# Calls of TensorE, ScalarE and VectorE in a new sequence in a four-stage graph network

### Which function is being tuned?

```python
x = layernorm(x + L0(x, adj))   # Xw = x@Wv+bv; transition = row-normalized adj*exp(leaky_relu(si+sj+ab))
                                # relu(sum over k=0..2 of T^k x @ Wk[k] + bk[k])
x = layernorm(x + L1(x, adj))   # 8 heads: Xp = x@Wp+bp, Xc = Xp@C^T
                                # relu(tanh(adj * Xc Xp^T) @ Xp)
x = layernorm(x + L2(x, adj))   # q,k,v of x; w = softmax over nodes of sum(q.k * adj)/8; w * v
x = layernorm(x + L3(x, adj))   # three adj @ (x@W) + b, relu after the first two
```

### Which lines change?

No instruction's shape or operands change. `load_bias` and `load_c` are made functions, the loop over late weights and the loop over stores are written out, in the same order as before. TensorE, ScalarE and VectorE get their calls in a new order. Among them: the second group of 6 warm matmuls moves ahead of the first product, the third ahead of the second chunk's products; ScalarE's `start` (an exponential on one column, L869) moves from the beginning to the middle; the split of weight section 5 moves back. GpSimd's list stays. The hunks left out move calls in the same way, by one to a few places.

```diff
@@ -317,6 +317,19 @@
                 a, b = sections[n]
                 sp.dma_start(w_raw[:, a:b], wraw[:, a - C * 2:b - C * 2]).then_inc(w_loaded[n], 16)
 
+            def load_bias():
+
+                sp.wait_ge(bias_zeroed, 1)
+                for p0 in (0, DH):
+                    sp.dma_start(bias_raw[p0:p0 + 3, :], bk).then_inc(bias_loaded, 16)
+
+            def load_c():
+
+                sp.wait_ge(c_zeroed, 1)
+                for q in range(QH):
+                    r = DH * q
+                    sp.dma_start(c_t[r:r + DH, :, r:r + DH], cT[q]).then_inc(c_loaded, 16)
+
             for c in range(C):
                 sp.dma_start(l0.xa_t[:, c], xT[0][:, c]).then_inc(xt0_loaded[c], 16)
             for c in range(C):
@@ -326,10 +339,7 @@
             load_weights(2)
             load_adj(l0)
             load_xt(l2)
-
-            sp.wait_ge(bias_zeroed, 1)
-            for p0 in (0, DH):
-                sp.dma_start(bias_raw[p0:p0 + 3, :], bk).then_inc(bias_loaded, 16)
+            load_bias()
             load_adj(l1)
             load_x(l0)
             load_xt(l3)
@@ -337,17 +347,17 @@
             load_x(l1)
             load_weights(3)
             load_adj(l3)
-            sp.wait_ge(c_zeroed, 1)
-            for q in range(QH):
-                r = DH * q
-                sp.dma_start(c_t[r:r + DH, :, r:r + DH], cT[q]).then_inc(c_loaded, 16)
+            load_c()
             load_x(l2)
             load_x(l3)
-            for n in range(4, len(sections)):
-                load_weights(n)
-            for t in lanes:
-                store(t)
-
+            load_weights(4)
+            load_weights(5)
+            load_weights(6)
+            load_weights(7)
+            store(l0)
+            store(l1)
+            store(l2)
+            store(l3)
             sp.wait_ge(stored, 16 * LANES * G)
 
         @block.tensor
...
@@ -672,55 +682,55 @@
 
 
             warm(WARM[0])
+            warm(WARM[1])
             has_weights(0, 0)
             a_xw1(l0, 0, [0])
             a_xw1(l0, 1, [0])
-            warm(WARM[1])
+            warm(WARM[2])
             has_weights(0)
             a_xw1(l0, 0, [1])
             a_xw1(l0, 1, [1])
             start()
             start_bias()
-            warm(WARM[2])
             has_weights(1)
             a_y2(l0, 0)
             a_y2(l0, 1)
-            a_y2(l1, 0)
             has_consts()
             a_xw1(l1, 0)
+            a_xw1(l1, 1)
             has_weights(2)
             a_si(l0)
+            a_y2(l1, 0)
             a_y2(l1, 1)
-            a_xw1(l1, 1)
             has_bias_rows()
             a_xw0(l0, 0)
+            a_si(l1)
             a_rsum(l0)
+            a_xw0(l0, 1)
+            a_rt(l0)
             a_xw0(l1, 0)
-            a_rt(l0)
-            a_xw0(l0, 1)
-            a_si(l1)
             a_y2(l2, 0)
...
@@ -770,12 +780,12 @@
             a_xht(l2, 1)
             b_qkv(l1, 1)
             a_xh(l2)
+            c_ak(l1)
             a_xht(l3, 0)
             a_xht(l3, 1)
             a_xh(l3)
-            c_ak(l1)
+            c_wt(l1)
             c_ax(l0)
-            c_wt(l1)
             b_x2t(l2)
...
@@ -961,15 +971,14 @@
 
 
             load_first()
-            start()
+            xa_hi(l0, [0])
             split_weights(0, 0)
-            xa_hi(l0, [0])
             xa_hi(l0, [1])
             split_weights(0, 1)
             split_weights(1, 0)
             split_weights(1, 1)
+            split_weights(1, 2)
             xa_hi(l1)
-            split_weights(1, 2)
             split_weights(2)
             a_y2(l0)
             xa_hi(l2)
@@ -980,37 +989,37 @@
...
@@ -1022,44 +1031,45 @@
             c_exp(l0)
             a_xht(l2)
             a_tanh(l3, 1)
+            b_qk(l1)
             a_xht(l3)
-            b_qk(l1)
             c_ax_hi(l0)
+            c_exp(l1)
             b_x2_hi(l2)
-            c_exp(l1)
+            start()
             c_h(l0, 1)
             c_h_hi(l0, 1)
             b_qk(l2)
             b_x2_hi(l3)
...
@@ -1249,61 +1259,60 @@
                 dve.tensor_tensor(t.yo[:, b, :], t.bank(b)[:, 0:D], t.x3[:, b, :], ALU.add).then_inc(y_ready[3], 1)
 
 
+            xa_lo(l0, [0])
             lo_of_weights(0, 0)
-            xa_lo(l0, [0])
             xa_lo(l0, [1])
             lo_of_weights(0, 1)
             lo_of_weights(1, 0)
-            start_bias()
             start()
             lo_of_weights(1, 1)
             lo_of_weights(1, 2)
-            z_constant()
+            start_bias()
             xa_lo(l1)
             lo_of_weights(2)
+            z_constant()
+            xa_lo(l2)
             a_z(l0)
             a_alpha(l0)
-            xa_lo(l2)
             a_rrec(l0)
+            a_z(l1)
             a_trans(l0)
...
@@ -1328,22 +1337,23 @@
             b_x2_lo(l1)
             a_scores(l2, 1)
             c_wsum(l0)
+            lo_of_weights(5)
             c_wmin(l0)
             a_scores(l3, 1)
             c_wnorm(l0)
             c_weigh(l0)
             norm_stats(2, l0)
+            a_sum(1, l2)
             norm_aggr(2, l0)
-            a_sum(1, l2)
             norm_eps(2, l0)
             norm_stats(1, l2)
+            c_wsum(l1)
+            norm_rows(2, l0)
             norm_aggr(1, l2)
-            norm_rows(2, l0)
             norm_eps(1, l2)
             a_sum(1, l3)
-            c_wsum(l1)
+            c_wmin(l1)
             norm_rows(1, l2)
-            c_wmin(l1)
...
+            norm_rows(3, l0, [1])
+            norm_aggr(3, l1, [0])
+            norm_eps(3, l1, [0])
             c_sum(l1, 1)
-            norm_stats(3, l1, [0])
-            norm_aggr(3, l1, [0])
             norm_stats(3, l1, [1])
-            norm_eps(3, l1, [0])
-            norm_rows(3, l0, [0])
-            norm_rows(3, l0, [1])
+            norm_rows(3, l1, [0])
             norm_aggr(3, l1, [1])
-            norm_rows(3, l1, [0])
             norm_eps(3, l1, [1])
             c_h_lo(l3, 2)
             c_sum(l2, 0)
             norm_rows(3, l1, [1])
             norm_stats(3, l2, [0])
+            norm_aggr(3, l2, [0])
+            norm_eps(3, l2, [0])
             c_sum(l2, 1)
-            norm_aggr(3, l2, [0])
             norm_stats(3, l2, [1])
+            norm_rows(3, l2, [0])
             c_sum(l3, 0)
             norm_aggr(3, l2, [1])
-            norm_eps(3, l2, [0])
             norm_stats(3, l3, [0])
+            norm_eps(3, l2, [1])
+            norm_aggr(3, l3, [0])
             c_sum(l3, 1)
-            norm_aggr(3, l3, [0])
-            norm_eps(3, l2, [1])
+            norm_eps(3, l3, [0])
             norm_stats(3, l3, [1])
-            norm_eps(3, l3, [0])
             norm_aggr(3, l3, [1])
-            norm_rows(3, l2, [0])
             norm_eps(3, l3, [1])
             norm_rows(3, l2, [1])
             norm_rows(3, l3, [0])
```

More of the change, by code:

```diff
@@ L687, in _ @@
             a_y2(l0, 1)
-            a_y2(l1, 0)
             has_consts()
             a_xw1(l1, 0)
+            a_xw1(l1, 1)
             has_weights(2)
             a_si(l0)
+            a_y2(l1, 0)
             a_y2(l1, 1)
-            a_xw1(l1, 1)
             has_bias_rows()
             a_xw0(l0, 0)
+            a_si(l1)
             a_rsum(l0)
+            a_xw0(l0, 1)
+            a_rt(l0)
             a_xw0(l1, 0)
-            a_rt(l0)
-            a_xw0(l0, 1)
-            a_si(l1)
             a_y2(l2, 0)
             a_y2(l2, 1)
+            a_rsum(l1)
             a_ty2(l0)
-            a_rsum(l1)
             a_si(l2)
+            a_rt(l1)
             a_xw0(l1, 1)
-            a_rt(l1)
-            a_tz(l0)
             has_c()
             a_ty2(l1)
+            a_tz(l0)
+            a_tz(l1)
+            a_xw1(l2, 0)
+            a_rsum(l2)
             a_y2(l3, 0)
-            a_rsum(l2)
-            a_tz(l1)
+            a_y2(l3, 1)
             a_rt(l2)
-            a_xw1(l2, 0)
-            a_y2(l3, 1)
             has_weights(3)
             a_xw1(l2, 1)
+            a_xw0(l2, 0)
             a_ty2(l2)
+            a_x1t(l0)
             a_si(l3)
-            a_xw0(l2, 0)
-            a_x1t(l0)
             a_xw0(l2, 1)
@@ L730, in _ @@
             a_xct(l0)
+            a_xct(l1)
             a_xp(l1)
-            a_xct(l1)
             a_rsum(l3)
+            a_xw1(l3, 0)
+            a_rt(l3)
+            a_scores(l0, l1, 0)
+            a_xw0(l3, 0)
+            a_xw1(l3, 1)
             a_x1t(l2)
[L735 to L738, removed]
             a_ty2(l3)
             a_scores(l0, l1, 1)
-            a_xw0(l3, 0)
             a_xw0(l3, 1)
@@ L745, in _ @@
             a_xht(l0, 0)
+            a_xht(l0, 1)
             a_xht(l1, 0)
-            a_xht(l0, 1)
             a_xht(l1, 1)
+            a_xh(l0)
             a_x1t(l3)
-            a_xh(l0)
+            a_xh(l1)
+            a_xct(l2)
+            a_xpt(l3)
             a_xp(l2)
-            a_xh(l1)
-            a_xpt(l3)
-            a_xct(l2)
             a_xp(l3)
@@ L758, in _ @@
             a_scores(l2, l3, 0)
```

(139 more changed lines are left out.)

### Where does the old version spend its time?

The page is one execution under the profiler, slowest core; times in us unless marked ns, Lnnn a source line. Parts: engine busy times, 40 slices in busy tenths (PEclk is TensorE's granted clock), DMA queues, the critical chain, the costliest instruction groups (busy, mean ns, idle before and its releaser), DMA issues.

```text
span 117.4 us, 2488 instructions; the slowest of 8 cores (115.6 to 117.4 us)
## 1 busy us (share of the span) xinstructions
PE 107.3 (91%) x956; PEld 98.3 (84%) x956; DVE 81.8 (70%) x240; ACT 63.0 (54%) x142; POOL 17.9 (15%) x34
## 2 busy tenths in 40 slices
PE   5989999999999999998999987889999999999920
PEld 5989999999998988997778865688999999999700
DVE  0225334767969939964979689998797856349992
ACT  2626036332593845665385694286549586986400
POOL 6000700000210300010130002220202300005360
PEclk9999599999999999999999999999999999999995
DMA  2999999300000000000000000000000000000405
GB/s 64 200 268 317 281 287 224 125 0 0 3 6 0 0 0 6 0 3 6 0 0 0 0 6 0 0 0 8 0 0 0 0 6 0 0 0 0 149 30 179
DMA packets 5462, 6.35 MB, mean 54 GB/s; under 512 B 838, under 2 KB 4166, under 8 KB 5452
## 3 DMA queue, kind: packets, MB, share of 16 engines
q1 hardware_dynamic: 5020, 5.68, 16.4%
q10 hardware_dynamic: 432, 0.53, 2.2%
HBM read 5.16 MB, written 1.05 MB: 53 GB/s over the span
## 4 chain that ended last, share of the span: by engine, by line
PE 72%; DVE 12%; DMA 6%; ACT 3%; POOL 2%; issue 2%; ACTq 1%; POOLq 0%; DVEq 0%
PE ps L357 11%; PE ps L358 10%; PE ps L359 10%; DMA wv_cols<-in_wvT 6%; PE ps L387 6%; PE ps L523 4%; PE ps L458 3%; PE ps L480 3%; PE ps L588 3%; PE ps L593 3%; PE ps L589 3%; DVE st L1095 3%; PE ps L380 3%; POOL rs L1434 2%; PE ps L498 2%; DVE space L1117 2%
## 5 line engine op out<-in xcount | busy, mean ns | idle before, releaser
L1434 POOL TENSOR_TENSOR rs<-ve,neg_half 128x2 f32<-128x2 f32 (+1 forms) x20 | 14.0, 706 | 86.2 <-DVE ve L1110 86.2
L357 PE MATMUL ps<-w_hi,split 128*128 128x256 f32 (+2 forms) x64 | 20.9, 327 | 0.1
L358 PE MATMUL ps<-w_lo,split 128*128 128x256 f32 (+2 forms) x64 | 19.6, 306 | 0.0
L359 PE MATMUL ps<-w_hi,split 128*128 128x256 f32 (+2 forms) x64 | 19.4, 303 | 0.0
L864 ACT ACTIVATE space<-ps 128x512 f32<-128x512 f32 x20 | 11.5, 598 | 4.5 <-PE ps L458 2.0
L1117 DVE TENSOR_SCALAR space<-space,mv,rs 128x256 f32<-128x256 f32 x32 | 11.9, 407 | 2.7 <-POOL rs L1434 2.5
L357 PEld LDWEIGHTS ps<-w_hi,split 128*128 128x128 f32 x64 | 12.8, 200 | 0.5 <-issue 0.5
L358 PEld LDWEIGHTS ps<-w_lo,split 128*128 128x128 f32 x64 | 12.8, 200 | 0.2
L359 PEld LDWEIGHTS ps<-w_hi,split 128*128 128x128 f32 x64 | 12.8, 199 | 0.0
L1095 DVE BATCH_NORM_STATS2 st<-space 128x6 f32<-128x256 f32 x32 | 12.3, 416 | 0.2
L1199 DVE TENSOR_TENSOR space<-ps,space 128x1024 f32<-128x1024 f32 x8 | 9.6, 1220 | 2.2 <-PE ps L523 2.1
(11 more groups left out here) (94 smaller groups left out, 232.6 us busy)
## 6 DMA issues: line engine op xcount, KB each, us to landing
w_raw<-in_wraw SPq DMA_DIRECT2D x5, 256.0 KB, 7.2
space<-in_x SPq DMA_DIRECT2D x4, 256.0 KB, 6.3
out<-space SPq DMA_DIRECT2D x8, 128.0 KB, 1.8
space<-in_xT SPq DMA_DIRECT2D x3, 256.0 KB, 7.5
space<-in_aT SPq DMA_DIRECT2D x4, 128.0 KB, 7.1
w_raw<-in_wraw SPq DMA_DIRECT2D x1, 384.0 KB, 6.8
wv_cols<-in_wvT ACTq DMA_DIRECT2D x1, 262.5 KB, 7.3
w_raw<-in_wraw ACTq DMA_DIRECT2D x2, 128.0 KB, 3.9
```

Of the source, the lines that this page charges most:

```text
L357: pe.matmul(dst, left[1], right[0], start=start, stop=False, skip_group_check=True)
L358: pe.matmul(dst, left[0], right[1], start=False, stop=False, skip_group_check=True)
L359: return pe.matmul(dst, left[0], right[0], start=False, stop=stop, skip_group_check=True)
L1434: pool.tensor_tensor(t.rs[n][:, part], t.ve[n][:, part], neg_half[:, part], ALU.pow)\
```

### What were the times without the change?

| | before |
|---|---|
| time, median of 3 runs | 118.14 us (118.11 to 118.97) |
| span of the profiled execution, slowest core (3) | 117.4 us |
| spans of the 8 cores | 115.6 to 117.4 us |
| mean granted TensorE clock, core 3 / the other cores | 0.971 / 0.989 to 0.997 |
| TensorE matmul busy, core 3 | 107.3 us (91%) |
| VectorE busy | 81.8 us (70%) |
| ScalarE busy | 63.0 us (54%) |
| GpSimd busy | 17.9 us (15%) |

### What was predicted before the run?

The prediction took TensorE as the bound, its matmuls busy 107.3 of 117.4 us. Its terms, 0.1 - 0.6 - 0.2 - 0.3 = -1.0 us, gave 117.2 us, range 115.6 to 118.9.

### What happened to the run time?

The kernel now needs 2.4% more time.

The changed kernel takes 121.51 us (median of 4 runs, 120.62 to 121.97); the kernel before took 118.2 us in the same measurement. The ratio is 1.0245, 95% interval 1.0195 to 1.0294: slower by about 2.9 us (the two medians differ by 3.3 us). The recorded execution took 120.62 us; its longest core span is 118.8 us. All comparisons leave out disturbed executions, in which cores run some per cent longer with either kernel.

A forecast was written before the change was run, and what follows sets the result against it.

The forecast's parts named there:

- They fill the 0.53 us and delay the two small columns: At the start: six warm matmuls ahead of start() fill core 3's wv_cols load stall; a_y2 shifts little, 0.1 us added.
- With the stall filled the dip may go: Near the start: core 3's 1.2 GHz dip, costing about 1.5 us, may vanish; four chances in ten, 0.6 us off.
- the way to the other side: Gap behind start_bias lowers the clock on more cores or longer, a reordered call stalls TensorE another microsecond: 119.5 us.
- The middle: 70 to 80 us, VectorE's stretch: c_ak(l1) and c_wsum(l1) come earlier; 0.2 us off for that and other stalls.
- The tail: Behind the last matmul: norm_eps of l2's second graph comes earlier, easing three back-to-back GpSimd roots (1.67 us); about 0.3 us off.

### Why was the prediction wrong?

The prediction was 117.2 us, 115.6 to 118.9, and more likely faster than slower. (Its terms add up to -1.0 us, which from 118.14 us gives 117.1.) The measured 121.51 us lies above the range, on the other side.

**The main cause, as the runs show it.** The change puts a second group of six warm matmuls ahead of the first product. The first product then starts at 6.4 to 7.6 us instead of 5.5 to 6.5 us, and `start`, which forms the small columns that the next products (`a_y2`) need, moves back as well. In cores where it comes latest, VectorE's last two low parts run beside GpSimd's split of the bias rows and take 0.90 us instead of 0.52 us. Since no warm group covers this place any more, TensorE stands 0.73 to 0.74 us, right behind a run of tiny 128x2 matmuls, and 0.9 to 1.4 us after it took up work again its granted clock falls to 0.50 for some 3.4 us. One to three cores of eight fell in each execution, and the metric takes the slowest. With the GpSimd split held back in the changed kernel, and nothing else touched, it took 118.76 us and no core fell. With the warm groups alone moved in the kernel before it took 121.41 us; with them alone put back in the changed kernel, 119.09 us. Whether the tiny matmuls ahead of the gap have a part in the fall was not tried.

**The 2.45% in its parts.** The rest of the new order, with the warm groups in their old places, gives +0.49%. Moving the groups, with the fall of the clock prevented by the held-back GpSimd split, adds 0.24%: six warm matmuls more ahead of the first product cost 0.98 to 1.15%, and six fewer behind the small columns give back 0.74 to 0.91% (each from two pairs of kernels; every ratio is known to 0.3 to 0.5% on either side, so the 0.24% is not clear of the noise). The slow low parts and the fall of the clock make the other 1.72%. In us that is 0.6, 0.3 and 2.0, 2.9 in all. The prediction had -0.5 us for the first (its middle and tail), +0.1 us for the second and -0.6 us for the third.

**"They fill the 0.53 us and delay the two small columns" to a start of `a_y2` between 0.2 us earlier and 0.3 us later: half right.** The stall for the `wv_cols` load went, and cores with their clock began `a_y2` at 11.0 to 11.7 us, near the 11.3 us of core 0 before. The three others began at 12.2 to 12.6 us. The step priced six warm matmuls at 1.50 us, from a group that ran at 2.4 GHz. Ahead of the first product they run while the clock is still at 1.2 GHz, for how long differs by core: sixteen took 5.47 us in core 0 and 6.67 us in core 1. With a warm group kept behind the small columns as well, so that only the delay counted, the kernel was 1.15% slower than with the groups in their old places. Set against the group that no longer stands behind the small columns, little of it is left in cores that keep their clock: 0.24%, or 0.3 us, against the 0.1 us in the sum.

**"With the stall filled the dip may go", minus 0.6 us: the step that failed, twice.** First, the base was misread. The dip of core 3, 0.971 of mean clock, was in the one recorded execution, whose core span was 117.4 us. (It lasted from 11.6 to 15.0 us, 3.4 us and not 3.0, and cost 1.7 us.) I took the 118.14 us median for a time that contained it. Of 37 later executions none had such a core; in those that the comparisons use the longest span was 115.5 to 117.0 us, and the time lay 1.7 to 2.8 us above the longest span, not the 0.7 us that I saw between a median and a span of different executions. There was next to nothing to win. Whether the stall of 0.53 us had led to that dip stays open: TensorE was busy without a break for 2.6 us between the two, and in the changed kernel with the groups put back one core had 0.41 us idle at the same call and kept its clock. Second, the sign was wrong: I looked at the wait before the 128x2 matmuls and not at the one that removing the group behind them would open. The prediction did name this as the way to the other side ("the gap left where warm matmuls stood behind start_bias lets the clock fall on more cores") but gave slower by over 1% only 0.18, and its 119.5 us for that way already counted another microsecond of stalls in the middle, where 0.4 us was found.

The Trainium skill, in "TensorE: Matmul & The Clock Gate", section "What's actually happening", says that the default state of the clock is throttled and that activity releases the throttle. The traces agree: the first warm matmuls of every core run at the slow rate (10 in 3.9 to 4.6 us, later groups of 6 in 1.50 us), and the level fell again behind the empty place. The Trainium skill, in "GPSIMD Engine Reference", section "Key points", says that GpSimd shares its SBUF interfaces with VectorE and that VectorE instructions with two SBUF inputs contend for them. The low parts are such instructions, and the traces agree: 0.90 against 0.52 us for two of them, and 1.77 against 0.69 us for the 128x512 one of section 2 beside the second step of the bias split.

**The middle, minus 0.2 us: the sign was wrong, the size small.** With the warm groups put back the rest of the new order is 0.49% slower (0.14 to 0.85%). Core 0 before, in the windows where TensorE's busy time differs most; here PE alone, then PEclk, DMA share, GB/s:

```profile
40.00:50.00 10.00, 10.00 (x135) 1.00 0.01 2
...
60.00:70.00 10.00, 9.53 (x134) 1.00 0.01 2
70.00:80.00 10.00, 8.30 (x62) 1.00 0.01 2
```

Core 0 of the changed kernel with the warm groups put back, the same windows:

```profile
40.00:50.00 10.00, 9.80 (x117) 1.00 0.01 2
...
60.00:70.00 10.00, 9.39 (x130) 1.00 0.01 2
70.00:80.00 10.00, 8.20 (x82) 1.00 0.01 2
```

TensorE loses 0.20, 0.14 and 0.10 us, 0.44 us in all. All eight cores show it: between 10 and 110 us TensorE stood idle for 3.0 us in every core of the kernel before, and for 3.4 us in every core with the rest of the new order. Of the 0.49%, which is 0.6 us, that is the larger part. The stretch from 70 to 80 us, where I had hoped for a gain, gave none. Which of the moved calls opens these stalls was not tried.

**The tail, minus 0.3 us: mis-sized.** From the end of the last matmul to the end of the last row scaling it was 2.90 us and is 2.84 us. GpSimd's three back-to-back roots are gone, as said, but its last root hangs on VectorE, which is busy without a break there: in core 0 VectorE began the last residual sum 0.17 us behind the last matmul before, and 0.41 us behind it after, because an aggregation of 0.18 us (`norm_aggr` of `l3`'s first graph) now stands ahead of it. The time moved from GpSimd's queue to VectorE's.

### What carries over to other kernels?

A filler matmul is worth its place only where TensorE would stand idle; ahead of the first product it is a delay, and at the slow level the dearest kind. Even behind the small columns, where TensorE waits 0.35 us, six warm matmuls of 1.5 us cost more than they saved: the least ratio of all, 0.9975 (0.9946 to 1.0003), came with that group left out and nothing added ahead of the first product. Taking fillers away opens the wait that they covered, so look at what ends that wait and at what other engines do meanwhile: here one added wait on GpSimd took back about 2.0 us of the 2.9 us that the change had cost. Before reckoning a clock dip of one recorded execution into a median, look in the spans and clocks of several executions that it is in the median at all.

### What did the runs show that I had not expected?

- The empty place alone is nearly harmless while it is short: of 21 cores in three recorded executions (the changed kernel, the one with the second group left out, the one with GpSimd held back) that had a gap of 0.41 us or less, one fell. All three with 0.73 to 0.74 us fell, and so did all eight of the kernel before with the groups moved, with gaps of 0.87 us and more.
- A core that falls early need not be the slowest: the one with the second group left out began `a_y2` at 10.00 us, spent some 3.4 us at 0.50, and ended at 116.2 us beside 115.5 to 116.0 us of the others.
- The PEclk column reads 1.00 in the first 5 us, while the warm matmuls there take about 0.42 us apiece and later ones about 0.25 us; the slow level at the start shows in the durations alone.
